# Attention with an exact softmax shift: the first pass runs twelve units ahead instead of sixteen, and the shift's chain moves into one step

**Profiler page.** One profiled execution on the slowest core, in us unless ns is written; L12 is line 12 of the kernel. 1 busy time (PEld: TensorE's weight loads), 2 busy tenths in 40 slices (PEclk: granted clock), 3 DMA queues, 4 the chain that ended last, 5 costly groups with the idle time before them and its releaser, 6 DMA issues.

```text
span 1205.0 us, 19595 instructions
## 1 busy us (share of the span) xinstructions
PE 1159.3 (96%) x5896; PEld 497.4 (41%) x5896; DVE 843.0 (70%) x1239; ACT 985.0 (82%) x2041; POOL 818.6 (68%) x844
## 2 busy tenths in 40 slices
PE   7885889999999999999999999999999999999997
PEld 6872223333333333333333333333333333333664
DVE  5877666777777777777777777777777777774686
ACT  4545888888999899989888899889989888898442
POOL 5871997777777777776767777777777667778420
PEclk9995999999999999999999999999999999999998
DMA  8853111111111111111111111111111111100011
GB/s 268 267 173 107 31 42 32 39 42 42 42 42 42 41 42 41 39 40 35 36 38 38 42 42 42 41 42 42 42 41 40 36 37 42 42 3 2 18 62 62
DMA packets 58361, 66.17 MB, mean 55 GB/s; under 512 B 25249, under 2 KB 35730, under 8 KB 58258
## 3 DMA queue, kind: packets, MB, share of 16 engines
q1 hardware_dynamic: 57698, 64.15, 19.2%
q10 hardware_dynamic: 560, 0.79, 0.2%
HBM read 49.17 MB, written 15.73 MB: 54 GB/s over the span
## 4 chain that ended last, share of the span: by engine, by line
PE 83%; POOL 2%; ACT 2%; DVE 2%; issue 1%; DMA 0%; SPq 0%; POOLq 0%; ACTq 0%; DVEq 0%
PE ps L1016 39%; PE ps L988 17%; PE ps L1003 10%; PE ps L1040 9%; PE ps L937 3%; PE ps L1031 3%; PE ps L960 1%; DVE negm L1315 1%; POOL key_sums L869 1%; ACT probs L1186 1%; ACT ps L1136 1%; POOL xs L904 1%; PE ps L716 1%; PE ps L951 0%; DMA shift_rows<-shift_t 0%
## 5 line engine op out<-in xcount | busy, mean ns | idle before, releaser
L1315 DVE TENSOR_REDUCE negm<-ps 128x1 f32<-128x1024 f32 x512 | 625.3, 1223 | 286.1 <-PE ps L988 286.1
L869 POOL TENSOR_TENSOR key_sums<-key_sums,probs 128x512 f32<-128x512 f32 x384 | 491.3, 1279 | 218.1 <-ACT probs L1186 208.2
L1186 ACT ACTIVATE probs<-ps 128x512 f32<-128x512 f32 x1024 | 559.0, 604 | 75.3 <-PE ps L1003 69.9
L1016 PE MATMUL ps<-probs,values 128*64 128x512 f32 x2048 | 550.0, 615 | 0.2 <-DVE ctx_even L1331 0.2
L1136 ACT ACTIVATE ps<-ps,negm 128x1024 f32<-128x1024 f32 x256 | 279.7, 1092 | 12.9 <-DVE negm L1315 12.9
L988 PE MATMUL ps<-k,q 48*128 48x512 f32 x1024 | 258.2, 504 | 19.1 <-ACT ps L1136 15.8
L988 PEld LDWEIGHTS ps<-k,q 48*128 48x128 f32 x1024 | 97.0, 187 | 427.2 <-issue 247.0
L1003 PE MATMUL ps<-q,k 50*128 50x512 f32 x1024 | 209.2, 405 | 3.2 <-ACT probs L1186 2.5
L1016 PEld LDWEIGHTS ps<-probs,values 128*64 128x64 f32 x2048 | 107.0, 135 | 158.5 <-ACT probs L1186 92.2
L1040 PE MATMUL ps<-wo_h,late 128*128 128x256 f32 x512 | 123.0, 305 | 0.0
L866 POOL TENSOR_TENSOR key_sums<-probs 128x512 f32<-128x512 f32 x64 | 81.7, 1276 | 54.1 <-ACT probs L1186 54.1
(11 more groups left out here) (88 smaller groups left out, 894.2 us busy)
## 6 DMA issues: line engine op xcount, KB each, us to landing
q<-qk_parts SPq DMA_DIRECT2D x384, 64.0 KB, 2.4
qk_parts<-late SPq DMA_DIRECT2D x16, 512.0 KB, 3.8
k<-qk_parts SPq DMA_DIRECT2D x64, 128.0 KB
k<-qk_parts SPq DMA_DIRECT2D x64, 64.0 KB
q<-shift_rows SPq DMA_DIRECT2D x256, 2.0 KB
out_dram<-values SPq DMA_DIRECT2D x16, 256.0 KB, 2.1
xs<-in_L_attn_x_dram SPq DMA_DIRECT2D x7, 512.0 KB, 5.1
probs<-in_x_dims_dram SPq DMA_DIRECT2D x5, 512.0 KB, 4.0
```

Source lines behind the costliest of these rows:

```text
L869: nc.gpsimd.tensor_tensor(total, total, new, ALU.add).then_inc(b_sum, 1)
L1016: mm = nc.tensor.matmul(ps[h * DV:(h + 1) * DV, bank_ctx, :], values[:, rows, g * DV:(g + 1) * DV], probs[:, n % RING, h, :], start=(kt == ...
L1186: nc.scalar.activation(probs[:, n % RING, h, :], ps[:, bank_scores(n, h), :], ACT.Exp).then_inc(b_exp2, 1)
L1315: nc.vector.tensor_reduce(negm[:, pb % 4, j % TPB:j % TPB + 1], ps[:, bank:bank + 2, :], AX.XY, ALU.max, negate=True).then_inc(b_max, 1)
```

**Timings so far.**

| | us |
|---|---|
| median of 3 runs | 1209.34 (1203.86 to 1210.88) |
| profiled execution | 1207.01, span 1205.0 |
| TensorE matmul busy | 1159.3 (96%) |
| ScalarE busy | 985.0 (82%) |
| VectorE busy | 843.0 (70%) |
| GpSimd busy | 818.6 (68%) |

**Task.**

```python
def _L0_attn_ref(x, W_attn, W_out, b_out):
    ...
    qg = q.reshape(B, N_KV, GROUP, L, D_K)
    scores = jnp.einsum('bkgqd,bkld->bkgql', qg, k) / D_K ** 0.5
    probs = jax.nn.softmax(scores, axis=-1)
    ctx = jnp.einsum('bkgql,bkle->bkgqe', probs, v)
    ctx = ctx.reshape(B, N_HEADS, L, D_V).transpose(0, 2, 1, 3).reshape(B, L, N_HEADS * D_V)
    return ctx @ W_out + b_out
...
x = x + _L0_attn_ref(_layernorm(x, axis=-1), L0_attn_W_attn, L0_attn_W_out, L0_attn_b_out)
x = x + _L0_ffn_ref(_layernorm(x, axis=-1), L0_ffn_W_base, L0_ffn_b_base, L0_ffn_A_s, L0_ffn_B_s, L0_ffn_A_r, L0_ffn_B_r, L0_ffn_W_router, L0_ffn_b_router)
```

**Patch.** LEAD goes from 16 to 12. A block's logarithm is now taken at the end of step 3 (of the block before it), where its last first-pass sum is made; in step 4 GpSimd makes the shift and its low part ahead of `add_keys`, ScalarE the high part ahead of `probabilities`, and VectorE the transpose ahead of `row_max`. Before, logarithm and shift were in step 0, the split in step 1 and the transpose in step 2, each behind the step's main work. For block 0 the logarithm comes one even unit earlier and the transpose one unit earlier.

```diff
--- before.py
+++ after.py
@@ -65,7 +65,7 @@
 E, R, TOP_K = 6, 16, 2
 NLR = R + E * R
 NF = D + NLR + E
-LEAD = 16
+LEAD = 12
 RING = 4
 FSET = 2
 SETS = TILES // FSET
@@ -726,7 +726,8 @@
 
 
 
-            at_shift, at_split, at_turn = 0, 1, 2
+
+            at_shift, at_turn = 3, 4
             at_sum, at_inverse, at_divide, at_high, at_low = 4, 5, 5, 6, 6
             at_out = (0, 4)
 
@@ -887,12 +888,11 @@
                 low_shift(0)
                 for n in range(UNITS):
                     pb, kt = n // TPB, n % TPB
+                    if kt == at_turn and pb + 1 < BLOCKS:
+                        new_shift(pb + 1)
+                        low_shift(pb + 1)
                     if kt > 0:
                         add_keys(n)
-                    if kt == at_shift and pb + 1 < BLOCKS:
-                        new_shift(pb + 1)
-                    if kt == at_split and pb + 1 < BLOCKS:
-                        low_shift(pb + 1)
                     if kt == at_divide and pb > 0:
                         divide(pb - 1)
                     if kt == at_low and pb > 0:
@@ -1188,22 +1188,23 @@
 
                 for j in range(0, LEAD - 1, 2):
                     sum_exp(j)
+                    if j == TPB - 2:
+                        log_sum(0)
                     if j == TPB:
-                        log_sum(0)
                         high_shift(0)
                 for n in range(UNITS):
                     pb, kt = n // TPB, n % TPB
+                    if kt == at_turn and pb + 1 < BLOCKS:
+                        high_shift(pb + 1)
                     probabilities(n)
-                    if kt == at_shift and pb + 1 < BLOCKS:
-                        log_sum(pb + 1)
-                    if kt == at_split and pb + 1 < BLOCKS:
-                        high_shift(pb + 1)
                     if kt == at_inverse and pb > 0:
                         invert(pb - 1)
                     if kt == at_high and pb > 0:
                         high_context(pb - 1)
                     if n + LEAD - 1 < UNITS and summed(n + LEAD - 1):
                         sum_exp(n + LEAD - 1)
+                    if kt == at_shift and pb + 1 < BLOCKS:
+                        log_sum(pb + 1)
                     if n in (UNITS - 11, UNITS - 7, UNITS - 3):
                         k = (n - UNITS + 11) // 4
                         for u in range(FSET):
@@ -1339,14 +1340,14 @@
 
                 for j in range(LEAD):
                     row_max(j)
-                    if j == TPB + 1:
+                    if j == TPB:
                         turn_shift(0)
                 for n in range(UNITS):
                     pb, kt = n // TPB, n % TPB
+                    if kt == at_turn and pb + 1 < BLOCKS:
+                        turn_shift(pb + 1)
                     if n + LEAD < UNITS:
                         row_max(n + LEAD)
-                    if kt == at_turn and pb + 1 < BLOCKS:
-                        turn_shift(pb + 1)
                     if kt in at_out and pb > QUAD:
                         dve.wait_ge(b_proj, halves(pb, at_out.index(kt)))
                         add_output(bank_out, pb)
```

**Estimate beforehand.** TensorE was taken to bound the kernel; minus 1.9 us at the front, plus 0.9 at the end, plus 2 in the first four blocks made it about 1 us slower: 1210 us, range 1202 to 1226.

**Outcome.** The edit cost 5.6% of the run time.

| | before | after |
|---|---|---|
| median us | 1208.53 | 1275.52 (1273.23 to 1279.94) |
| ratio to before | | 1.0564, 95% interval 1.0519 to 1.0609 |
| span of the profiled execution | 1205.0 | 1275.1 |
| TensorE matmul busy | 1159.3 (96%) | 1181.4 (93%) |
| ScalarE busy | 985.0 (82%) | 1004.9 (79%) |

What follows compares the result with a forecast made beforehand.

Steps and rivals of the forecast that it cites:

- nearly absorbed: Step 4 of steady blocks: ScalarE's added logarithm, wait for GpSimd and cast, about 0.8 us, mostly fit its idle 0.20 and 0.34 us.
- The first four blocks: GpSimd's two 1.3 us bias operations precede the shift; ScalarE's waits grow to about 2.5 us, TensorE sees part: plus 2 us.
- attention's first probabilities: At the front, the first probabilities would start near 110.5 us instead of 112.39: 1.9 us won.
- The rows' landing: Shift rows read back through DRAM would land at about 618 us, against scores issued at 618.22: just in time.
- The shorter lead: Only the kernel's two ends can shrink: 1.9 us won at the front, 0.9 given back at the end, net about minus 1.
- The end of attention: The last units get first-pass work beside them, 1.67 us instead of 1.44 alone: four times 0.23, 0.9 us given back.
- the larger risk: Upward: every 0.3 us by which the step's chain or the rows' landing overruns its slack costs 18 us over 59 blocks.

**Why the prediction was wrong.**

**The main cause.** The change puts ScalarE's cast of the shift ahead of the probabilities in step 4, and the cast waits 0.49 us for the shift, which GpSimd can make only behind its own `add_keys` of step 3 and the block's last row maximum. Logarithm, wait and cast start the probabilities 0.95 us late (1.04 us after ScalarE's read of the row sums instead of 0.09), and the next second-pass scores, which need a bank of PSUM (TensorE's output memory) that the first half of these probabilities frees, start 0.81 us late and take 0.11 us longer. TensorE had no idle time in the steady part, so each block of eight units grew from 15.69 to 16.60 us: 51 us over 56 blocks, of 67 for the kernel. The new order alone, with sixteen units of lead kept, took 1264.84 us against 1208.75 before. With the logarithm also two steps earlier it took 1262.02; with the shift then made one step earlier, and nothing else changed, 1223.9, and the block was back at 15.73 us.

**The step that failed: "nearly absorbed".** The prediction put the 0.8 us of logarithm, wait and cast in step 4 against ScalarE's idle times of 0.20 and 0.34 us, with the block's reciprocal, at 613.78 us in the kernel before, as the deadline, and charged the steady blocks nothing. The size of the addition was nearly right (0.95). The deadline was wrong: it is the next unit's second-pass scores, issued at 611.84 us in the kernel before. In the changed kernel, where they wait, they follow 0.65 us after the start of the probabilities (714.69 after 714.04); before, the probabilities started at 611.06, so the bank was free by 611.71 and the slack was 0.13 us. A delay of 0.95 less 0.13 is 0.82 us; 0.81 was measured. The idle time of 0.20 us counted as slack was labelled with its releaser, those same scores: it is a wait for something that the delay itself moves. The code says it in one line, `pe.wait_ge(b_exp2, 2 * n - 1)`: `scores(n)` waits for the first exponential of unit n-1.

**The first four blocks: mechanism right, size wrong.** GpSimd's bias operations ahead of the shift were foreseen, with a wait of ScalarE of about 2.5 us of which TensorE would feel a part, plus 2 us in all. ScalarE waited 2.66 us in the first block; TensorE felt all of it, 2.8 to 3.2 us a block, and its granted clock fell to the lower level after each wait, so that two of these blocks took 19.5 and 19.7 us instead of 17.2. The fifth block's reciprocal came 10.5 us late though attention's first probabilities came 2.9 us earlier (109.49 against 112.39 us; 1.9 had been forecast).

**The rows' landing: it held.** The shift's rows, written to DRAM and read back, were forecast as just in time, some 6 us after the transpose. They take 5.63 us where TensorE waits for them, and its waits for the rows rose only from 0.6 to 6.9 us in all, 3.5 of it at the start. With the cast moved to GpSimd, where blocks are 15.9 us, they were 14.5 us in 17 times: there is little room. With the lead alone cut and the chain spread over three steps as before, they were 327 us and the kernel took 1730.68 us.

**The shorter lead.** Forecast as minus 1 us at the two ends, and nothing in the steady part. It added about 11 us (1275.52 us with it, 1264.84 with the new order alone): the traces show some 4 us won by the fifth block and 15 lost in the next 56, as the last row maximum, done at 713.63 us, is now the last thing that the shift waits for, behind `add_keys` at 713.48.

**The end of attention.** The last blocks cost 4.3 us, forecast as 0.9. The last shift stands behind GpSimd's operations for the next stage, the cast waits 1.42 us for it and TensorE 2.01.

**The warning that was given.** The prediction named an overrun of the chain as the larger risk, every 0.3 us a block being 18 us, and ended its range at 1226 us. By that rule the 0.9 us that came are 53; the 56 steady blocks grew by 55.

What stays open: with the shift early and the lead at sixteen 16 us are left. The trace puts the most of it in the first and the last blocks, where the low part of the shift is still made behind GpSimd's other work (a transpose waits 2.5 us for it, at the end 4.85), but no run moved the low part. Why the rows come up to 1.1 us late in a few of the steady blocks is not known.

**What to carry to other kernels.**

An operation put ahead of an engine's main work costs next to nothing if its input is a step old (0.04 us a block here), and nearly its whole wait, on a saturated neighbour, if the input is made in the same step by an engine that is still at the step before: look at when that engine comes free, not at how short the chain's operations are. Idle time counts as slack only if what ends it doesn't wait for the work that is delayed; for each operation that will be late, find the first one on the saturated engine that waits for it, by the semaphore in the code, and measure the gap there. A short lead and a chain in one step are one decision: cutting the lead takes away just the step in which the handoffs were hidden.

**What the runs showed of the hardware.**

Handoffs between engines are short here: the cast starts 0.03 us after the shift's end, the low part 0.08 after the cast's, the transpose 0.03 after that. The four operations of about 0.2 us take 0.95 us from 713.71 to 714.66; it is the busy engine at the head, not the hops, that costs. The rows' way through DRAM is the long part, 5.63 us for 16 KB written and four reads of 2 KB: 1.78 us from the transpose's start to the first read's issue, 2.52 us of issues, and 1.33 us from there to the waiting scores. The Trainium skill (DMA: Bandwidth & Descriptors, Anatomy of one DMA) puts a fixed cost of about 2.0 us on each DMA of the GpSimd path, whatever its size; on SyncE's queue here the write took 1.49 us from its issue to the read's issue, so a small transfer costs about as much, somewhat less.

What had not been expected is how much a wait costs beyond itself. With the lead alone cut, waits for the rows of 5.1 us on average (327.3 us in 64 times) made the blocks some 8 us longer (about 24 instead of 15.69), since the matmuls after each wait ran at the lower of the two clock levels (granted clock 0.50): 1.97 us for a context against 1.08, and 18.8 us of TensorE work in a block against 15.7.
